# First attention of a fused layer kernel: the softmax division moved from the weights to the context

### What does this kernel compute?

```python
scores = jnp.einsum('bcxhd,bcyhd->bhcxy', qc, k3)
scores = jnp.where(valid[None, None], scores, -jnp.inf)
probs = jax.nn.softmax(scores, axis=-1)
ctx = jnp.einsum('bhcxy,bcyhd->bcxhd', probs, v3).reshape(b, s, e)
return ctx @ Wo.T + bo
```

### Which lines change?

The vector engine transposes the bare exponentials. The context products work on them, group by group, into the first 128 columns of the half's bank. Four more products per group, with a 128x32 mask that joins each head's 32 keys as weights, put the sums into the next 128 columns, laid out like the context. The vector engine then takes the reciprocal of these 128 columns and multiplies the context by it, one step of its loop after the group's transpose has been used. A context product of a half waits until the product of that half's group before has been read. Three semaphores of a later stage become one, counted up in the same order, and the two warming calls of the tail go from eight to three products each.

```diff
-            def probabilities(n):
+            def weights_turned(n):
                 h, g = n % 2, n // 2
                 dve.wait_ge(S_["b_exp"], n + 1)
-                own.link(V.tensor_reduce(small[:, h, 16:32], grouped(z(h, 4 + g)), AX_X, ALU.add))
-                own.link(V.reciprocal(small[:, h, 32:48], small[:, h, 16:32]))
-                own.link(V.tensor_tensor(grouped(z(h, 4 + g)), grouped(z(h, 4 + g)), spread(small[:, h, 32:48], S), ALU.mult))
                 V.transpose(z(h, 8 + g), z(h, 4 + g)).then_inc(S_["b_pt"], 1)
 
-            for n in range(2 * NG + 1):
+            def normalised_context(n):
+                h, g = n % 2, n // 2
+                inv = z(h, 4 + g)[:, 0:GB * S]
+                dve.wait_ge(S_["b_ctx"], n + 1)
+                own.link(V.reciprocal(inv, ps[h][:, 1, GB * S:2 * GB * S]))
+                V.tensor_tensor(z(h, 3)[:, g * GB * S:(g + 1) * GB * S], ps[h][:, 1, 0:GB * S], inv,
+                                ALU.mult).then_inc(S_["b_mul"], 1)
+
+            for n in range(2 * NG + 3):
                 if n < 2 * NG:
                     scores(n)
-                if n >= 1:
-                    probabilities(n - 1)
+                if 1 <= n < 2 * NG + 1:
+                    weights_turned(n - 1)
+                if n >= 3:
+                    normalised_context(n - 3)
...
             for h in HALVES:
-                act.wait_ge(S_["b_ctx"], h + 1)
-                linear(z(h, 0), ps[h][:, 1, :], cols0[:, R_L0V:R_L0V + 1]).then_inc(S_["b_ctxc"], 1)
+                act.wait_ge(S_["b_mul"], 2 * NG - 1 + h)
+                linear(z(h, 0), z(h, 3), cols0[:, R_L0V:R_L0V + 1]).then_inc(S_["b_ctxc"], 1)
...
                 pe.wait_ge(S_["b_vx"], n + 1)
+                if n >= 2:
+                    pe.wait_ge(S_["b_mul"], n - 1)
                 for b in range(GB):
                     for q in range(HG):
                         r = slice(q * QUAD, (q + 1) * QUAD)
                         at = (b * HG + q) * S
-                        col = (g * GB + b) * S
-                        ins = T.matmul(ps[h][r, 1, col:col + S], z(h, 12 + g)[:, b * D + q * QUAD:b * D + (q + 1) * QUAD],
-                                       z(h, 8 + g)[:, at:at + S], start=True, stop=True, tile_position=(0, q * QUAD))
-                if g == NG - 1:
-                    ins.then_inc(S_["b_ctx"], 1)
+                        T.matmul(ps[h][r, 1, b * S:(b + 1) * S], z(h, 12 + g)[:, b * D + q * QUAD:b * D + (q + 1) * QUAD],
+                                 z(h, 8 + g)[:, at:at + S], start=True, stop=True, tile_position=(0, q * QUAD))
+
+                for q in range(HG):
+                    r = slice(q * QUAD, (q + 1) * QUAD)
+                    ins = T.matmul(ps[h][r, 1, GB * S:2 * GB * S].rearrange("p (b s) -> p b s", b=GB), vmask[:, 0:QUAD],
+                                   z(h, 8 + g).rearrange("p (b q s) -> p b q s", b=GB, q=HG)[:, :, q, :],
+                                   start=True, stop=True, tile_position=(0, q * QUAD))
+                ins.then_inc(S_["b_ctx"], 1)
 
             for n in range(2 * NG + 2):
                 if n < 2 * NG:
                     scores(n)
                 if n >= 2:
                     if n >= 2 * NG:
-                        keep_warm(8, ps[0][:, 0, :])
+                        keep_warm(3, ps[0][:, 0, :])
                     context(n - 2)
...
                 T.matmul(ps[h][:, (0, 2, 1)[n], :], wl[s][:, n * D:(n + 1) * D], cf[:, h], start=True, stop=True
-                         ).then_inc(S_[("f_q", "f_k", "f_v")[n]], 1)
+                         ).then_inc(S_["f_qkv"], 1)
```

More of the change, by code:

```diff
@@ L305, in network @@
             x_tr x_f a_hid a_relu a_mask a_out a_tr a_cond var rstd xn xn_late
-            b_qk b_k b_rep b_qe b_vr b_vx b_sc b_sub b_exp b_pt b_ctx b_ctxc b_out b_res b_tr c_act
+            b_qk b_k b_rep b_qe b_vr b_vx b_sc b_sub b_exp b_pt b_ctx b_mul b_ctxc b_out b_res b_tr c_act
             c_pe c_out d_r1 d_z d_e d_zt d_ztc d_zl d_hid d_relu d_r2 d_out d_res d_tr d_xf
             e_xl e_w e_hid e_hi e_lo e_acc e_accc e_accd e_gx e_p1 e_p1c e_p2 e_p2c e_sum e_g1 e_g1c e_g2 e_gw e_gl e_ge e_out
-            f_q f_k f_v f_ke f_qe f_ln f_qd f_den f_ratio f_u f_o f_og f_tr f_x f_y f_ft f_w1 f_h f_w2 f_w2g
+            f_qkv f_ke f_qe f_ln f_qd f_den f_ratio f_u f_o f_og f_tr f_x f_y f_ft f_w1 f_h f_w2 f_w2g
             g_res g_tr g_xf
@@ L593, in split_weights @@
                     split(arena[:, f].rearrange("p a n -> p (a n)"), lambda part: w_part(f, part), k + "_w")
-            pool.wait_ge(S_["b_ctx"], 2)
+            pool.wait_ge(S_["b_ctx"], 2 * NG)
             for h in HALVES:
@@ L784, in keys @@
                 def keys():
-                    act.wait_ge(S_["f_k"], l * 2 + (h + 1))
+                    act.wait_ge(S_["f_qkv"], l * 6 + (3 * h + 2))
                     nc.scalar.activation(z(h, 9), ps[h][:, 2, :], ACT.Relu, bias=col(V_BK, s))
                     nc.scalar.activation(z(h, 6), ps[h][:, 2, :], ACT.Exp, bias=col(V_BK, s)).then_inc(S_["f_ke"], 1)
-                act.wait_ge(S_["f_q"], l * 2 + (h + 1))
+                act.wait_ge(S_["f_qkv"], l * 6 + (3 * h + 1))
                 nc.scalar.activation(z(h, 4), ps[h][:, 0, :], ACT.Exp, bias=col(V_BQ, s)).then_inc(S_["f_qe"], 1)
@@ L1285, in products @@
                 ksum, kv = small[:, h, 0:HB], small[:, h, HB:2 * HB]
-                dve.wait_ge(S_["f_v"], l * 2 + (h + 1))
+                dve.wait_ge(S_["f_qkv"], l * 6 + (3 * h + 3))
                 done = own.mark(V.scalar_tensor_tensor(z(h, 9), ps[h][:, 1, :], col(V_BV, s), z(h, 8), ALU.add, ALU.mult))
```

### Where does the old version spend its time?

The page is one execution under the profiler, slowest core; times in us unless marked ns, Lnnn a source line. Parts: engine busy times, 40 slices in busy tenths (PEclk is TensorE's granted clock), DMA queues, the critical chain, the costliest instruction groups (busy, mean ns, idle before and its releaser), DMA issues.

```text
span 620.1 us, 9580 instructions
## 1 busy us (share of the span) xinstructions
PE 581.6 (94%) x3303; PEld 409.0 (66%) x3303; DVE 428.3 (69%) x1029; ACT 336.7 (54%) x556; POOL 127.2 (21%) x116
## 2 busy tenths in 40 slices
PE   9676899999989999989999999999998999999997
PEld 4565677888864555647465655657476888577787
DVE  4899535577487668575867768575847566898954
ACT  4074334344436656576667566576654344498742
POOL 0320240242200021213213041211210664000000
PEclk9989999999999999999999999999999999999999
DMA  4123903550005001010101001010000000000001
GB/s 110 54 60 63 264 4 102 121 104 1 1 0 170 1 2 52 1 52 2 51 0 36 15 0 51 0 51 0 2 2 0 1 0 1 0 2 0 2 1 35
DMA packets 43995, 21.90 MB, mean 35 GB/s; under 512 B 14704, under 2 KB 41067, under 8 KB 43958
## 3 DMA queue, kind: packets, MB, share of 16 engines
q1 hardware_dynamic: 43958, 21.42, 12.9%
HBM read 20.82 MB, written 0.52 MB: 34 GB/s over the span
## 4 chain that ended last, share of the span: by engine, by line
PE 61%; DVE 26%; issue 6%; ACT 5%; DVEq 0%; POOL 0%; POOLq 0%
PE ps L1822 9%; PE ps L1714 9%; PE ps L1732 9%; PE ps L1816 6%; PE ps L1953 5%; PE ps L1979 4%; PE ps L1986 2%; PE ps L1791 2%; DVE small L1264 2%; DVE z L1260 2%; DVE z L1269 2%; DVE zr L1201 2%; PE ps L1465 1%; PE ps L1628 1%; PE ps L1458 1%
## 5 line engine op out<-in xcount | busy, mean ns | idle before, releaser
L748 ACT ACTIVATE zr<-ps 128x512 fp32r<-128x512 f32 x96 | 57.5, 599 | 76.4 <-PE ps L1714 72.8
L1201 DVE SCALAR_TENSOR_TENSOR zr<-ps,zr 128x512 fp32r<-128x512 f32 x96 | 64.7, 690 | 46.6 <-ACT zr L748 46.1
L545 POOL TENSOR_TENSOR rstd<-mv,minus_half 128x4 f32<-128x4 f32 x34 | 38.0, 1118 | 203.3 <-DVE mv L954 203.3
L1822 PEld LDWEIGHTS ps<-wl,z 128*128 128x128 f32 x512 | 64.1, 192 | 17.5 <-issue 9.6
L1822 PE MATMUL ps<-wl,z 128*128 128x128 f32 x512 | 68.4, 276 | 0.0
L1816 PE MATMUL ps<-cf,wl 128*128 128x512 f32 x128 | 63.2, 606 | 1.0
L1465 PE MATMUL ps<-filler 128*128 128x512 bf16 x236 | 61.4, 393 | 0.9 <-POOL filler L534 0.9
L817 ACT ACTIVATE z<-ps,vl 128x512 f32<-128x512 f32 x64 | 43.1, 687 | 25.7 <-PE ps L1816 25.6
L1732 PE MATMUL ps<-zr 128*128 128x512 f32 x144 | 46.1, 401 | 4.8 <-DVE zr L1201 4.7
L1714 PE MATMUL ps<-zr 128*128 128x512 f32 x144 | 45.1, 394 | 1.5 <-DVE zr L1129 1.5
L653 ACT ACTIVATE cf<-ps,vl 128x512 f32<-128x512 f32 x32 | 24.9, 778 | 35.0 <-PE ps L1802 34.9
(11 more groups left out here) (271 smaller groups left out, 1184.4 us busy)
## 6 DMA issues: line engine op xcount, KB each, us to landing
wl<-in_L_attn_W SPq DMA_DIRECT2D x16, 256.0 KB
big<-in_L_cond_weight SPq DMA_DIRECT2D x32, 64.0 KB, 1.7
arena<-in_L_cond_expert_wi SPq DMA_DIRECT2D x1, 1024.0 KB, 6.4
arena<-in_L_cond_expert_wo SPq DMA_DIRECT2D x4, 256.0 KB, 7.5
big<-in_L_ffn_q_w SPq DMA_DIRECT2D x2, 512.0 KB, 5.1
big<-in_L_ffn_k_w SPq DMA_DIRECT2D x2, 512.0 KB, 7.2
tree_v<-in_L_ffn_v_w SPq DMA_DIRECT2D x2, 512.0 KB, 7.1
arena<-in_L_cond_share_wi SPq DMA_DIRECT2D x1, 768.0 KB, 7.6
```

Of the source, the lines that this page charges most:

```text
L545: nc.gpsimd.tensor_tensor(rstd[:, half, :], mv[:, half, :, 1], minus_half[:, :], ALU.pow).then_inc(S_["rstd"], 1)
L748: nc.scalar.activation(hidden_part(h, n, 0), ps[h][:, n % 2, :], ACT.Relu).then_inc(S_[k + "_hi"], 1)
L1201: V.scalar_tensor_tensor(hidden_part(h, n, 1), ps[h][:, n % 2, :], 0.0, hidden_part(h, n, 0), ALU.max, ALU.subtract).then_inc(S_[k + "_lo" ...
L1822: ins = T.matmul(ps[h][:, 2, tok(h, i)], z(h, c)[:, tok(h, i)], wl[s][:, 4 * D + FF + c * D:4 * D + FF + (c + 1) * D], start=False, stop=( ...
```

### How fast was the old version?

| what | before |
|---|---|
| time, median of 3 runs (lowest, highest) | 622.82 us (622.18, 623.61) |
| time of the profiled execution | 621.99 us |
| its span | 620.1 us |
| tensor engine busy | 581.6 us (94%) |
| vector engine busy | 428.3 us (69%) |
| scalar engine busy | 336.7 us (54%) |
| mean granted tensor clock | 0.997 of full |

### Did it help?

New time over old: 0.9968, so close to no change.

| what | before | after |
|---|---|---|
| time, median of 20 runs (lowest, highest) | 622.64 us (622.01, 625.0) | 620.62 us (618.93, 624.18) |
| time of the profiled execution | 621.99 us | 618.99 us |
| its span | 620.1 us | 617.2 us |
| tensor engine busy | 581.6 us (94%) | 580.3 us (94%) |
| vector engine busy | 428.3 us (69%) | 426.1 us (69%) |

The ratio is 0.9968, with a 95% interval of 0.9954 to 0.9983: 2.0 us less. The changed kernel's runs lie in two heaps, ten at 618.9 to 619.7 us with a mean granted clock of 0.999 or 1.0 and ten at 621.5 to 624.2 us with 0.989 to 0.992, so its median falls into the gap between them.

What follows compares the result with a forecast made beforehand. The vector engine was taken to set the first attention's pace; eight groups saving 3.0 us, less 0.2 for the ends and nothing for semaphores, net 2.8, gave 620.0 us, range 618.4 to 622.4.

Steps and rivals of the forecast that it cites:

- A group saves 0.37 us, eight save 3.0, and the two ends of the stage cost 0.2 together: 2.8 us.: First attention, vector engine: 1.61 us removed per group, about 1.24 added; eight groups save 3.0 us, net 2.8.
- the two ends of the stage: First attention: first transpose 1.6 us sooner, against a last reciprocal and product after the last context; net 0.2 us loss.
- The sum products fit into the tensor engine's idle time.: First attention: four sum products, 0.48 us per group, fit into roughly 1.2 us idle; vector engine stays the limit.
- The stretch at a granted clock of 0.60 is spared.: First attention: the earlier first transpose should spare this slow tensor stretch, though third and fourth groups' scores may be awaited.
- The merged semaphores cost nothing.: Three semaphores of a later stage merged into one: claimed to add no time.
- The strongest way to lose: the clock falls at the thinly warmed end of the stage.: Clock falls into loop or output product, 1.5 us each; two stretches plus unoverlapped sum product give 623.5 us; slower 0.09.

### Why was the prediction right about the time and wrong in two terms of its sum?

The forecast was 620.0 us, faster, and 620.62 was measured. The main cause of the gain is the one forecast: in the first attention the vector engine sets the pace, and its work per group became shorter. A loop step fell from 3.65 to 3.11 us, and the stage from 32.20 to 27.91 us. With the removed sum and short reciprocal put back as dead work the step rose to 4.12 us and the kernel took 630.03 us.

- *A group saves 0.37 us, eight save 3.0, and the two ends of the stage cost 0.2 together: 2.8 us.* Under-sized. The prices were close: the reciprocal of 128 columns, estimated at 0.95 us from those of 16 and 32, took 0.925, the product 0.292 as read. What was left out are the links. The old row of reduce, reciprocal, product and transpose had each instruction wait for the one ahead; after the change only two such waits are left in a step, the transpose counts 0.62 instead of 0.71 us and the reciprocal 0.85. The step saved 0.54 us and the stage 4.29, about eight times the step, so the two ends together cost nothing instead of 0.2: up to the fourth maximum the stage took 6.15 us instead of 9.00, and behind the eighth 9.24 instead of 8.47.
- *The sum products fit into the tensor engine's idle time.* Right. They took 3.7 us busy over the eight groups, 0.46 each and under the 0.48 that was allowed, and only the fourth group's scores held the vector engine up, by 0.9 us, as was feared.
- *The stretch at a granted clock of 0.60 is spared.* Right, and small. (The 0.60 was a mean; from 43.1 to 46.5 us the clock stood at 0.50.) With warming products in the wait ahead of that stretch of the kernel before, and nothing else changed, its clock stayed at 1.00 and the loop reached its fourth maximum 0.26 us sooner. The median fell by 0.9 us, but only 0.3 of that against the runs of the kernel before whose mean clock was as high as in its profile.
- *The merged semaphores cost nothing.* Wrong, and the step that failed outright. In the kernel before, merging them alone cost 1.8 us (624.38 against 622.59); taking the merge out of the changed kernel gave 1.3 us of the time back among its runs at full clock, and 1.7 us of the span. With the merge 36 more instructions run (9,616 against 9,580), among them two more register instructions of the vector engine in each layer inside the loop, where the target of the merged counter is worked out. In two layers GpSimd's subtraction then got in ahead of the vector engine's 512-column instruction, which took 1.32 us instead of 0.43, on the path that sets the end; how the merge brings that order about is not shown. The Trainium skill, page "SBUF — State Buffer", section "Who interferes with whom", says that a vector instruction in a two-port mode and a GpSimd instruction share a pair of ports that the first to issue holds for its whole length. The trace agrees in that the second of the two is stretched: GpSimd's and the vector engine's took 1.04 and 1.32 us in one order, 1.33 and 0.43 in the other. The stretch, 0.89 and 0.29 us, is somewhat less than the length of the first, and whether the vector instruction runs in a two-port mode the trace does not tell.
- *The strongest way to lose: the clock falls at the thinly warmed end of the stage.* That rival came true in part. Ten of the twenty runs show a mean clock of 0.989 to 0.992 and took 621.5 us or more, against 619.7 or less for the others. With the warming products at the end of the stage taken out altogether all twelve runs were like that, at 622.12 us, and the granted clock stood at about 0.50 from 60.2 to 67.1 us, under the output product, which cost 1.75 us (the price had been 1.5 for a stretch of 3.8 us). In that run it stood at 0.50 a second time near 185 us of the span, far behind the stage, for 0.7 us more. So where the clock fell in those ten stays open: at the end of the stage, at the later place or at both. No profile of one of them is there, and with the end of the stage filled more densely the mean clock was still low in two of seven runs.

So it was luck that the sum came out near the mark: an under-sized gain met two losses, one that it had priced at nothing and one that it had kept for the rival: 4.3 us gained in the stage, 1.7 lost in the layers, and 2 us or more lost to the clock in half of the runs.

### What carries over to other kernels?

Price a chain of dependent vector instructions by its step in the trace, with the waits between them, not by the lengths alone: what follows something independent starts sooner (here a transpose counted 0.62 us in place of 0.71). A change to a semaphore's count inside a loop can cost time when two engines start on the same event, here 1.8 us; look for instruction pairs that begin within 0.01 us of each other and see which order each version has. When warming products are thinned where an engine's wait grows, look at many runs and their mean clock, as one profile may show only one kind of run, and look along the whole span for the stretches where it fell.

### What was not expected of the hardware?

- The order of two instructions that start within 0.01 us of each other went with the semaphores: in all three profiles without the merge (the kernel before, the one with its wait filled, the changed one with the merge undone) the vector engine was first in the fourth and sixth of seven layers, and in all five with the merge in neither. Each loss cost the path 0.85 us, though the recorded starts look alike in either order. Whether the extra register instructions bring the order about isn't shown.
- The vector engine's reciprocal took about 6 ns per column more from 32 columns (353 ns) to 128 (925 ns), while its product of 128 columns took 292 ns.
- Without warming products at the end of the stage, the tensor engine was busy 1.79 of 4 us; the granted clock fell within that stretch to 0.50, half of its upper level of 2.4 GHz, and the output product took 3.78 us instead of 2.35.
- The clock fell at the same place in one execution and not in another. Near 180 us of the span the tensor engine waits over 2.3 us for the vector engine, far from the change. In the changed kernel without warming products that wait was 2.34 us and the granted clock then stood at 0.50 from 183.1 to 186.5 us; in the changed kernel itself it was 2.37 us and the clock stayed at 1.00.
